# Attention in units of four heads: probabilities added over key tiles on GpSimd and VectorE, one product with ones per half

## Chip, cores and metric

One core of one Trainium2 chip. The metric is device time in microseconds for one execution; lower is better. Median of three runs before: 922.83 us (920.47 to 927.64).

## What is computed

One transformer block on x of shape (2, 1024, 512) in float32: layer norm, causal attention with 16 heads of 32 and a linear position bias (ALiBi), projection, layer norm and residual; then a mixture of eight experts (top 2) with a shared expert, again between norms. The change touches attention:

```python
scores = jnp.einsum('bqhd,bkhd->bhqk', q, k) / 32
bias = slopes[:, None, None] * (pos[None, :] - pos[:, None])
scores = jnp.where(causal, scores + bias, finfo.min)
attn = jax.nn.softmax(scores, axis=-1)
out = jnp.einsum('bhqk,bkhd->bqhd', attn, v).reshape(B, S, H)
x = x + layernorm(out @ w_proj + b_proj)
```

## The kernel before, in words

The engines' programs are written out by hand, with semaphores between them; each engine runs its list in order. Three phases follow each other: QKV in four chunks of 512 rows, attention, and the rest by a list (`PLAN`) of small units, then the experts.

Attention has `STEPS` = 8 steps, one for each batch and group of four heads. Two things run together in step `it`: the row maxima of step `it` and the softmax products of step `it - 1`.

- *Maxima.* TensorE (`max_scores`, L1556) multiplies 128 queries of a head with all keys up to them: 32 units a step, 128 to 1024 keys wide, 96 rows in the contraction (high and low parts). VectorE (`row_max`, L1156) adds an ALiBi table to the scores in PSUM and takes the maximum in one instruction (L1165). GpSimd makes the table, one for each head (`alibi_table`, L826). A unit waits until the maximum two units earlier is taken. After the last, VectorE forms the shifts (L1176), TensorE transposes them (L1675), ScalarE and VectorE split them into a high and a low row (L984, L1183), and two DMAs put these into rows 96 and 97 of the query tile (`store_rows`).
- *Softmax products.* `SCORE_UNITS` (L114) has 24 units a step: a pair of heads, a half of the queries (`qc`), a tile of 128 keys (`j`). TensorE forms scores with keys on the partitions (`scores_of`, L1623; on the diagonal a product with `future` masks), ScalarE takes the exponential into `probs` (`exps`, L965; three buffers of two heads), and TensorE multiplies them with the values and with a tile of ones, 32 columns each (`values_of`, L1638): four products with `tile_position` side by side in the array, accumulated over the key tiles. So sums of probabilities come from TensorE. ScalarE copies values and sums out (`copy_out`, L990).

`pe_step` (L1678) sets the order: scores of unit v, values of unit v - 1, then the maxima units that `spread_maxima` (L120) gives to v. The last step has no maxima; it carries the projection of the first chunk instead (`project_first`, L1656, at units 6, 7, 9, 10).

SyncE's queue carries the loads and stores: `load_pair` (L571) fetches queries and keys for two heads once the values two steps earlier are through; `store_pair` sends sums and values out, VectorE inverts the sums (`invert_sums`, L1231), `store_recips` stores them, and GpSimd multiplies the heads with them at the projection (`normalise_heads`, L865). The shared expert's weights are split by GpSimd (L877) and VectorE (`split_low`, L1253) during the last step.

## Time and profile before

| | |
|---|---|
| median of three runs | 922.83 us |
| profiled execution, own time | 923.38 us |
| its span | 921.5 us |
| mean granted TensorE clock | 0.946 |
| TensorE, VectorE, ScalarE, GpSimd busy | 87%, 51%, 42%, 26% |

A busy share is over the whole span. TensorE's matmuls are pipelined and their ends are modelled, so busy times of neighbouring groups overlap. The granted clock is a share of full speed (1.0 is 2.4 GHz, 0.5 is 1.2 GHz).

### The profile page before, as it was taken

Reading aid. Unit: us, or ns where it says so; the run is one execution under the profiler, and the core shown is the slowest. Engines: PE = TensorE matmul, PEld = TensorE weight load, DVE = VectorE, ACT = ScalarE, POOL = GpSimd, SP = SyncE. Lnnn points to the kernel's source line nnn. Section 1 sums busy time; section 2 is a strip of 40 time slices with the busy share of each in tenths; the row PEclk is TensorE's granted clock in tenths of the full one; section 3 lists DMA queues with packets and bytes.
Section 4 is the critical chain, followed back from the end, with each engine's and each line's share of the span. In section 5 each row is a group of like instructions: output and inputs, shape, how many; then the busy total and the mean of one; then the engine's idle time right before and its main releaser. Section 6 shows DMA issues by size and latency. Waiting matters only on the chain. (4 is left out here: it accounts for less than half of the span.)

```text
span 921.5 us, 15471 instructions
## 1 busy us (share of the span) xinstructions
PE 800.5 (87%) x4674; PEld 489.9 (53%) x4674; DVE 473.3 (51%) x1161; ACT 391.0 (42%) x714; POOL 238.8 (26%) x202
## 2 busy tenths in 40 slices
PE   4999999589999999999999897969796859899874
PEld 3877876334444444444444342455555647577642
DVE  5544438556564646465656125373737516444066
ACT  5122221146555565656565537244445524344011
POOL 4700023314122222222222112033433420000660
PEclk9999999789999999999999999979798879999987
DMA  9999966453443434344444403433531328974364
GB/s 289 258 283 274 361 163 226 119 112 92 95 93 95 94 95 92 93 92 94 92 93 126 139 19 104 148 109 135 184 117 64 115 69 206 252 205 112 103 212 164
DMA packets 108877, 133.34 MB, mean 145 GB/s; under 512 B 51920, under 2 KB 70992, under 8 KB 107792
## 3 DMA queue, kind: packets, MB, share of 16 engines
q1 hardware_dynamic: 93088, 112.87, 42.9%
q0 software_dynamic: 15728, 19.73, 9.8%
q8 instruction: 29, 0.48, 0.2%
q14 instruction: 32, 0.26, 0.1%
HBM read 84.54 MB, written 50.59 MB: 147 GB/s over the span
## 5 line engine op out<-in xcount | busy, mean ns | idle before, releaser
L976 ACT ACTIVATE probs<-ps,key_bias 128x512 f32<-128x512 f32 (+3 forms) x384 | 201.5, 577 | 162.0 <-PE ps L1634 111.7
L1165 DVE CUSTOM_DVE_ANT_0 ps<-ps,alibi 128x1024 f32<-128x1024 f32 (+7 forms) x256 | 190.9, 779 | 149.3 <-PE ps L1565 145.3
L830 POOL TENSOR_SCALAR alibi<-rel_b,slp 128x1024 f32<-128x1024 f32 x32 | 91.2, 2852 | 318.4 <-DVE rowmax L1165 228.2
L1651 PE MATMUL ps<-probs,ones 128*32 128x512 f32 (+3 forms) x768 | 164.8, 504 | 0.0
L1651 PE MATMUL ps<-probs,v_st 128*32 128x512 f32 (+3 forms) x768 | 164.8, 504 | 0.0
L1565 PE MATMUL ps<-k_st,q_st 96*128 96x512 f32 (+3 forms) x384 | 113.8, 387 | 22.4 <-DVE rowmax L1165 13.8
L1631 PE MATMUL ps<-q_st,k_st 98*128 98x512 f32 (+3 forms) x384 | 126.6, 395 | 7.4 <-ACT probs L976 3.6
L1565 PEld LDWEIGHTS ps<-k_st,q_st 96*128 96x128 f32 x384 | 63.6, 192 | 114.3 <-DVE rowmax L1165 83.3
L1631 PEld LDWEIGHTS ps<-q_st,k_st 98*128 98x128 f32 x384 | 72.2, 196 | 44.8 <-ACT probs L976 31.3
L1774 PE MATMUL ps<-xsT,w13r 128*128 128x256 bf16 (+1 forms) x552 | 70.3, 288 | 14.9 <-DMA xsT<-rows_by_expert 14.9
L1774 PEld LDWEIGHTS ps<-xsT,w13r 128*128 (+1 forms) x552 | 59.8, 111 | 27.8 <-issue 16.6
L912 POOL DMA_INDIRECT res_t<-results_by_tile,result_c x32 | 30.9, 967 | 124.2 <-DMA results_by_tile<-ro 111.4
L1634 PE MATMUL ps<-future,identb 128*128 128x128 bf16 x256 | 58.4, 234 | 0.0
L1552 PE MATMUL ps<-xT_hi_a,wqkv_hi 128*128 128x512 f32 x128 | 50.8, 397 | 4.3 <-DVE xT_lo_a L1147 4.3
L1466 DVE TENSOR_TENSOR gr<-sil,ps 128x256 bf16<-128x256 f32 (+1 forms) x69 | 28.5, 419 | 48.7 <-ACT sil L1055 48.5
L1055 ACT ACTIVATE sil<-ps 128x256 f32<-128x256 f32 (+1 forms) x69 | 26.4, 383 | 62.8 <-PE ps L1774 61.3
L871 POOL TENSOR_TENSOR att_c<-att_c,rec_c 128x512 f32<-128x512 f32 x16 | 23.5, 1489 | 107.1 <-DMA rec_c<-one_over_sums 107.1
L1552 PE MATMUL ps<-xT_lo_a,wqkv_hi 128*128 128x512 f32 x128 | 50.1, 392 | 0.0
L1552 PE MATMUL ps<-xT_hi_a,wqkv_lo 128*128 128x512 f32 x128 | 50.0, 390 | 0.0
L1651 PEld LDWEIGHTS ps<-probs,v_st 128*32 128x32 f32 x768 | 31.1, 108 | 32.8 <-issue 20.5
L1800 PE MATMUL ps<-wp_c,att_c 128*128 128x512 f32 x96 | 43.8, 611 | 4.6 <-POOL att_c L871 4.6
L950 ACT ACTIVATE qk_out<-ps,bqk_a 128x512 fp32r<-128x512 f32 x32 | 22.0, 690 | 60.2 <-PE ps L1552 40.9
(181 smaller groups left out, 1192.8 us busy)
## 6 DMA issues: line engine op xcount, KB each, us to landing
qk_split<-qk_out SPq DMA_DIRECT2D x32, 512.0 KB, 8.5
q_st<-qk_split SPq DMA_DIRECT2D x48, 256.0 KB, 4.4
k_st<-qk_split SPq DMA_DIRECT2D x48, 256.0 KB, 6.2
results_by_tile<-ro SPq DMA_DIRECT2D x23, 256.0 KB, 2.4
w13r<-in_w POOLq DMA_DIRECT2D x16, 352.0 KB, 33.0
x_a<-in_x SPq DMA_DIRECT2D x4, 1024.0 KB, 8.2
v_rows<-v_out SPq DMA_DIRECT2D x16, 256.0 KB, 3.8
v_st<-v_rows SPq DMA_DIRECT2D x16, 256.0 KB, 6.7
```

The costliest lines, as they stand in the source:

```text
L830: pool.tensor_scalar(alibi[h % 2][:, :], rel_b[:, :], slp[par][:, h:h + 1], None, ALU.mult).then_inc(b_alibi, 1)
L912: pool.indirect_dma_start(out=res_t[c % 2][:, k, t, :], out_offset=None, in_=ro_d[:, :], in_offset=bass.IndirectOffsetOnAxis(result_c[:, c ...
L976: act.activation(probs[:, v % 3, e, 0:width], ps[:, score_bank(v, e), 0:width], ACT.Exp, bias=key_bias[par][:, 2 * pair + e, j - 4 * qc + ...
L1165: dve.tensor_tensor_reduce(scores, scores, alibi[h % 2][:, S - width:S], 1.0, -3e38, ALU.add, ALU.max, rowmax[:, h, i:i + 1]).then_inc(b_m ...
L1466: dve.tensor_tensor(gr[0:r, s % 2, m, :], sil[0:r, n % 4, :], ps[0:r, 4 + n % 4, TS:2 * TS], ALU.mult).then_inc(e_gr, 1)
L1552: last = pe.matmul(dst, lhsT, rhs, start=start and n == 0, stop=stop and n == len(terms) - 1)
L1565: last = pe.matmul(ps[:, max_bank(u) + c // 512, 0:w], q_st[par][0:96, h, i * P:(i + 1) * P], k_st[par][0:96, h, c:c + w], start=True, sto ...
L1631: last = pe.matmul(ps[:, score_bank(v, e), 0:width], k_st[par][0:98, h, j * P:(j + 1) * P], q_st[par][0:98, h, q0:q0 + width], start=True, ...
L1634: last = pe.matmul(ps[:, score_bank(v, e), 0:P], identb[:, :], future[:, :], start=False, stop=True)
L1651: last = pe.matmul(ps[row:row + HD, 6 + g % 2, q0 - CH * qc:CH], lhsT, probs[:, v % 3, e, 0:width], start=j == 0, stop=j == 4 * qc + 3, ti ...
L1774: last = pe.matmul(ps[0:r, 4 + n % 4, k * TS:(k + 1) * TS], w13r[:, bass.ds(e, 1), k, d, m * P:m * P + r] .rearrange("p o n -> p (o n)"), ...
L1800: last = pe.matmul(ps[:, at + t % 2, :], att_c[:, g, t * P:(t + 1) * P], wp_c[:, g, :], start=g == 0, stop=g == GROUPS - 1)
```

## The change

- **Units of four heads.** 12 units a step (`UNITS`): half of the queries and key tile, all four heads. Scores use three banks in turn; `values_of` multiplies with the values only, four heads side by side, into one bank.
- **Sums.** The exponentials of a half's first key tile (j = 0) go into `totals`, the others into `probs` (two buffers of four heads). `add_probs` adds each of them to `totals`: heads 0 to 2 on GpSimd, head 3 on VectorE (in the last step head 0 on GpSimd, 1 to 3 on VectorE). When a half is complete, `sum_of` multiplies its `totals` with ones, once; VectorE copies the result to `raw_s`, and DMAs take it on. A buffer of `probs` is written again only after its values and both adds.
- **Position term.** Rows 96 to 99 of queries and keys now hold it in the contraction of the maxima: keys have 1, 1, position, position (`load_key_rows`, once), queries 0, 0 and the slope in two parts (one more DMA for each half). The row maximum adds a mask that is the same for every head, so GpSimd makes no table. The scores of the softmax use rows 0 to 97, as before; `store_rows` overwrites rows 96 and 97 of the queries.
- **Order.** The maxima go by width. 12 of the next step's 32 (the narrowest) are taken ahead in units 9 to 11, the others in units 0 to 7; maxima, sums and the shift's transposition share two pairs of banks in turn (`Turns`). `pe_step` puts a unit's first turn between the third and the fourth score.
- **Loads.** By halves of columns instead of pairs of heads, each once the scores that read the half are through.
- **Behind attention.** The last step's second sum is a unit of the `PLAN`, its inversion another; `split_low` stands behind the wait for the last values; tiles have new places.

The core of the diff:

```diff
-SCORE_UNITS = [(pair, qc, j) for pair in range(2) for qc in range(2) for j in range(4 * qc + 4)]
-MAX_UNITS = [(h, i) for h in range(4) for k in range(QT // 2) for i in (QT - 1 - k, k)]
+UNITS = [(qc, j) for qc in range(2) for j in range(4 * qc + 4)]
+MAX_UNITS = [(h, i) for i in range(QT) for h in range(4)]
...
+SHIFT_AT = 8
+SUM_AT = (6, 2)
+MAX_AT = {0: range(12, 16), 1: range(16, 18), 2: range(18, 20), 3: range(20, 21), 4: range(21, 24),
+          5: range(24, 27), 6: range(27, 30), 7: range(30, 32)}
+AHEAD_AT = {9: range(0, 4), 10: range(4, 8), 11: range(8, 12)}
...
-PROJ_AT = [6, 7, 9, 10]
-ROOTS_AT = [17, 22]
+PROJ_AT = [4, 5, 7, 8]
+ROOTS_AT = [11, 12]
...
-PLAN = [("proj", 1, 0), ("tr", 0, 0), ("tr", 0, 1), ("hilo", 0), ("proj", 1, 1), ("gate", 0),
+PLAN = [("proj", 1, 0), ("sums",), ("tr", 0, 0), ("tr", 0, 1), ("hilo", 0), ("invert",),
+        ("proj", 1, 1), ("gate", 0),
...
-            probs = place(a, "probs", [P, 3, 2, CH], F32)
-            raw = place(a, "raw", [P, 2, HALVES, CH], F32)
+            totals = place(a, "totals", [P, 2, 4, CH], F32)
+            probs = place(a, "probs", [P, 2, 4, CH], F32)
+            raw = place(a, "raw", [P, HALVES, CH], F32)
+            raw_s = place(a, "raw_s", [P, CH], F32)
...
+            def sp_step(it, par, more=True):
+                first = isinstance(it, int) and it == 1
+                if not first:
+                    store_att(it - 2, 1)
+                load_values(it, par)
+                if not first:
+                    store_sums(it - 2, 1)
                 if more:
+                    sp.wait_ge(b_shift, it)
+                    sp.wait_ge(b_kbias, it)
+                    load_slopes(it + 1, 1 - par)
+                    sp.wait_ge(b_st, 4 * ((it - 1) * NS + GROUP_LAST[0] + 1))
+                    load_queries(it + 1, 1 - par, 0)
+                store_att(it - 1, 0)
+                if not first:
+                    store_recips(it - 2)
+                store_sums(it - 1, 0)
+                if more:
+                    sp.wait_ge(b_st, 4 * ((it - 1) * NS + GROUP_FIRST[1] + CH // P))
+                    load_keys(it + 1, 1 - par, 0)
                 store_rows(it, par)
                 if more:
+                    sp.wait_ge(b_st, 4 * it * NS)
+                    load_half(it + 1, 1 - par, 1)
...
-                pool.tensor_scalar(alibi[h % 2][:, :], rel_b[:, :], slp[par][:, h:h + 1], None,
-                                   ALU.mult).then_inc(b_alibi, 1)
+            def add_probs(it, v, heads):
+                g, a = UNITS[v][0], ADDED.index(v)
+                _, width = span_of(v)
+                wait_alone(pool, b_exp, 4 * (it * NS + v) + heads)
+                if v == GROUP_FIRST[g] + 1:
+                    wait_alone(pool, b_pv, it * NS + GROUP_FIRST[g] + 1)
+                else:
+                    wait_alone(pool, b_added, it * NA + a)
+                total = totals[:, g, 0:heads, CH - width:CH]
+                pool.tensor_tensor(total, total, probs[:, a % 2, 0:heads, 0:width], ALU.add
+                                   ).then_inc(b_added, 1)
...
                 if v == 0:
                     act.wait_ge(b_kbias, it + 1)
+                if j == 0:
+                    into = totals[:, qc, :, :]
+                    if not (isinstance(it, int) and it == 0):
+                        act.wait_ge(b_total, 2 * it - 1 + qc)
+                else:
+                    a = ADDED.index(v)
+                    into = probs[:, a % 2, :, :]
...
+                    if a >= 2 or not (isinstance(it, int) and it == 0):
+                        act.wait_ge(b_added, it * NA + a - 1)
+                        act.wait_ge(b_added_v, it * NA + a - 1)
...
-                    alibi[h % 2][:, S - width:S], 1.0, -3e38, ALU.add, ALU.max,
+                    mask_b[:, S - width:S], 1.0, -3e38, ALU.add, ALU.max,
...
+            def add_probs(it, v, heads):
+                g, a = UNITS[v][0], ADDED.index(v)
+                _, width = span_of(v)
+                dve.wait_ge(b_exp, 4 * (it * NS + v) + 4)
...
+                total = totals[:, g, heads:4, CH - width:CH]
+                dve.tensor_tensor(total, total, probs[:, a % 2, heads:4, 0:width], ALU.add
+                                  ).then_inc(b_added_v, 1)
...
+            def dve_step(it, par, turns):
                 for v in range(NS):
-                    if v == 8 and not (isinstance(it, int) and it < 2):
+                    if v == SHIFT_AT:
+                        shifts(it, par)
+                    if v == SHIFT_AT + 1:
+                        shift_low(it, turn_bank(turns.slot(("shift",), par)))
+                    for item in turns.items[v][:1]:
+                        dve_turn(it, par, turns, item)
+                    add_behind(it, v)
+                    if v == 5 and not (isinstance(it, int) and it == 1):
                         invert_sums(it - 2)
...
+                    for item in turns.items[v][1:]:
+                        dve_turn(it, par, turns, item)
...
-                                     q_st[par][0:96, h, i * P:(i + 1) * P],
-                                     k_st[par][0:96, h, c:c + w], start=True, stop=True)
+                    last = pe.matmul(ps[:, at + c // 512, 0:w],
+                                     q_st[par][0:100, h, i * P:(i + 1) * P],
+                                     k_st[par][0:100, h, c:c + w], start=True, stop=True)
...
-                    for row, lhsT in ((HD * e, v_st[par][:, j, HD * h:HD * (h + 1)]),
-                                      (64 + HD * e, ones[:, :])):
-                        last = pe.matmul(ps[row:row + HD, 6 + g % 2, q0 - CH * qc:CH], lhsT,
-                                         probs[:, v % 3, e, 0:width], start=j == 0,
-                                         stop=j == 4 * qc + 3, tile_position=(0, row))
+                source = totals[:, qc, :, :] if j == 0 else probs[:, ADDED.index(v) % 2, :, :]
+                for h in range(4):
+                    last = pe.matmul(ps[HD * h:HD * (h + 1), OUT_BANK, CH - width:CH],
+                                     v_st[par][:, j, HD * h:HD * (h + 1)], source[:, h, 0:width],
+                                     start=j == 0, stop=j == 4 * qc + 3, tile_position=(0, HD * h))
...
+            def sum_of(it, g, at):
+                pe.wait_ge(b_added, it * NA + (3, NA)[g])
+                pe.wait_ge(b_added_v, it * NA + (3, NA)[g])
+                for h in range(4):
+                    last = pe.matmul(ps[HD * h:HD * (h + 1), at, :], ones[:, :], totals[:, g, h, :],
+                                     start=True, stop=True, tile_position=(0, HD * h))
...
+                    for h in range(3):
+                        score_of(it - 1, v, 1 - par, h)
+                    for item in items[:1]:
+                        pe_turn(it, par, turns, item, loads)
+                    score_of(it - 1, v, 1 - par, 3)
+                    if v == 0 and not first:
+                        values_of(it - 2, NS - 1, par)
+                    elif v:
...
                         values_of(it - 1, v - 1, 1 - par)
...
+                    for item in items[1:]:
+                        pe_turn(it, par, turns, item, loads)
```

## Rows read from the trace of the kernel before

**Rows 1.** The page, its first line and its first part.
```profile
span 921.5 us, 15471 instructions
...
PE 800.5 (87%) x4674; PEld 489.9 (53%) x4674; DVE 473.3 (51%) x1161; ACT 391.0 (42%) x714; POOL 238.8 (26%) x202
```
**Rows 2.** Table by stretch: six middle steps, their sum and mean.
```profile
core 0: us, PE busy (x) PEld busy (x) DVE busy (x) ACT busy (x) POOL busy (x), PEclk, DMA share, GB/s
228.20:276.00 47.80, 46.06 (x323) 22.01 (x323) 26.96 (x71) 27.56 (x53) 12.57 (x9) 0.96 0.40 91
276.00:322.60 46.60, 44.63 (x324) 21.49 (x323) 26.89 (x72) 27.40 (x53) 12.60 (x9) 1.00 0.40 93
...
415.60:463.70 48.10, 46.19 (x323) 22.10 (x323) 26.98 (x71) 27.43 (x53) 12.60 (x9) 0.96 0.39 89
...
sum 282.10, PE 270.56 PEld 129.97 DVE 161.36 ACT 164.72 POOL 75.00; mean PE 45.09 PEld 21.66 DVE 26.89 ACT 27.45 POOL 12.50
```
**Rows 3.** The same table for L1651 alone, one step.
```profile
core 0: us, PE busy (x) PEld busy (x), PEclk, DMA share, GB/s
276.00:322.60 46.60, 20.41 (x192) 3.99 (x192) 1.00 0.40 93
```
**Rows 4.** Timeline, TensorE, first maximum of step 1.
```profile
186.68 1.33 PE L1565 MATMUL ps<-k_st,q_st 96*128 96x512 f32 x3 [7.35 <-DMA k_st<-qk_split]
```
**Rows 5.** Table by stretch, columns as in rows 2: step 1, last step, later phase.
```profile
180.50:228.20 47.70, 39.78 (x262) 19.26 (x263) 25.22 (x66) 22.56 (x43) 12.18 (x5) 0.89 0.53 116
517.00:573.00 56.00, 49.77 (x302) 20.41 (x301) 17.32 (x38) 31.87 (x59) 8.89 (x7) 1.00 0.35 107
700.00:760.00 60.00, 42.03 (x240) 31.84 (x241) 24.22 (x93) 27.69 (x48) 22.11 (x21) 0.80 0.27 84
```
**Rows 6.** The last step, L1666 alone, columns as in rows 3.
```profile
517.00:573.00 56.00, 14.77 (x32) 5.75 (x32) 1.00 0.35 107
```
**Rows 7.** Timeline, TensorE: scores, a round of values in two passes, next maxima.
```profile
start us, us, engine line op out<-in xcount [idle before <-releaser]
...
409.28 0.64 PE L1631 MATMUL ps<-q_st,k_st 98*128 98x512 f32 x2
409.85 0.62 PE L1651 MATMUL ps<-probs,v_st 128*32 128x512 f32 x1
...
410.30 0.59 PE L1651 MATMUL ps<-probs,v_st 128*32 128x512 f32 x1
...
410.84 0.62 PE L1565 MATMUL ps<-k_st,q_st 96*128 96x512 f32 x2
```
**Rows 8.** One line of the kernel, GpSimd multiply: duration ns min/median/max.
```profile
L871 POOL TENSOR_TENSOR att_c<-att_c,rec_c x16: 1258/1278/4189, 498.4 to 656.6; 128x512 f32<-128x512 f32 x16
```
**Rows 9.** Groups of instructions by form: busy, mean ns, idle before.
```profile
L976 ACT ACTIVATE probs<-ps,key_bias 128x512 f32<-128x512 f32 x192 | 121.4, 684 | 79.8 <-PE ps L1631 50.2 <-PE ps L1634 29.5
...
L830 POOL TENSOR_SCALAR alibi<-rel_b,slp 128x1024 f32<-128x1024 f32 x32 | 91.2, 2852 | 318.4 <-DVE rowmax L1165 228.2 <-DMA slp<-in_slopes 90.1
...
L1303 DVE TENSOR_TENSOR x_c<-y_c,x_c 128x512 f32<-128x512 f32 x16 | 10.0, 687 | 0.4
...
L842 POOL TENSOR_SCALAR key_bias<-pos_b,slp 128x8 f32<-128x8 f32 x32 | 9.3, 309 | 19.2 <-ACT probs L976 19.2
```
**Rows 10.** Timeline, VectorE and GpSimd, three places.
```profile
463.43 1.44 DVE L1176 SCALAR_TENSOR_TENSOR shift<-pos_b,slp,rowmax 128x8 f32<-128x8 f32 x4
463.60 2.85 POOL L830 TENSOR_SCALAR alibi<-rel_b,slp 128x1024 f32<-128x1024 f32 x1 [6.24 <-DVE rowmax L1165]
...
510.01 0.64 DVE L1176 SCALAR_TENSOR_TENSOR shift<-pos_b,slp,rowmax 128x8 f32<-128x8 f32 x4
...
571.75 3.15 DVE L1255 TENSOR_TENSOR s_lo<-s_raw,s_hi 128x1408 fp32r<-128x1408 f32 x2
571.84 5.41 POOL L871 TENSOR_TENSOR att_c<-att_c,rec_c 128x512 f32<-128x512 f32 x2 [4.60 <-DMA rec_c<-one_over_sums]
```
**Rows 11.** DMA issues: count, KB each, median us from issue to landing.
```profile
k_st<-qk_split SPq DMA_DIRECT2D x48, 256.0 KB, 6.2
...
sums<-raw SPq DMA_DIRECT2D x32, 4.0 KB, 5.9
```
**Rows 12.** One line of the kernel, SyncE's issue of a load: duration ns min/median/max.
```profile
L579 SPq DMA_DIRECT2D k_st<-qk_split x48: 316/396/1518, 128.9 to 472.2; - x48
```

More of the change, by code:

```diff
@@ L200 @@
         ("hid", 3, 2), ("experts",)]
-SEATED = [u for u in PLAN if u[0] in ("tr", "proj", "gate", "logits", "hid", "rank", "count")]
+SEATED = [u for u in PLAN if u[0] in ("sums", "tr", "proj", "gate", "logits", "hid", "rank", "count")]
 ROOTS = [(0, 0), (0, 1)] + [u[1:] for u in PLAN if u[0] == "root"]
@@ L265, in build @@
         ones_b = place(ctx, "ones_b", [P, P], BF16)
-        empty = place(ctx, "empty", [P, 1, D], BF16)
+        sums = place(ctx, "sums", [P, HD], F32)
+        recips = place(ctx, "recips", [P, HD], F32)
         pos_b = place(ctx, "pos_b", [P, 16], F32)
@@ L897, in _ @@
                     wait_alone(pool, c_ghi, c * MT + m + 1)
+                    if c == 0 and m == 0:
+                        for n in range(2):
+                            wait_alone(pool, att_stored[n], 16 * STEPS)
+                        wait_alone(pool, sums_in, 16 * 8 * STEPS)
                     if c:
@@ L1638, in values_of @@
[L1638 to L1654 removed]
+            pe.wait_ge(future_in_place, 16)
@@ new lines, in score_of @@
+            def score_of(it, v, par, h):
+                qc, j = UNITS[v]
+                q0, width = span_of(v)
+                at = score_bank(v, h)
+                if not (4 * v + h < 3 and isinstance(it, int) and it == 0):
+                    pe.wait_ge(b_exp, 4 * (it * NS + v) + h - 2)
+                last = pe.matmul(ps[:, at, 0:width], k_st[par][0:98, h, j * P:(j + 1) * P],
+                                 q_st[par][0:98, h, q0:q0 + width], start=True, stop=P * j != q0)
+                if P * j == q0:
+                    last = pe.matmul(ps[:, at, 0:P], identb[:, :], future[:, :],
+                                     start=False, stop=True)
+                last.then_inc(b_st, 1)
@@ new lines, in pe_turn @@
+            def pe_turn(it, par, turns, item, loads):
+                at = turn_bank(turns.slot(item, par))
+                evacuated(it, turns.before(item))
+                if item[0] == "max":
+                    _, u, ahead = item
+                    if u == 0:
+                        pe.wait_ge(b_in[(par + ahead) % 2][0], 16 * 7 * loads[ahead])
+                    if u == SMALL:
+                        pe.wait_ge(b_in[(par + ahead) % 2][1], 16 * 7 * loads[ahead])
+                    max_scores(it + ahead, u, (par + ahead) % 2, at)
+                elif item[0] == "sum":
+                    sum_of(it - item[2], item[1], at)
+                else:
+                    transpose_shifts(it, at)
@@ L1681, in pe_step @@
+            def pe_step(it, par, turns, loads):
+                first = isinstance(it, int) and it == 1
+                if first:
                     pe.wait_ge(b_init, 1)
-                    pe.wait_ge(b_rows_init, 1)
+                    pe.wait_ge(b_krows, 16 * 4)
+                    pe.wait_ge(b_shlo, 1)
                 pe.wait_ge(b_rows, 32 * it)
                 for v in range(NS):
-                    if not maxima and v in PROJ_AT:
+                    items = turns.items[v] if turns else []
+                    if turns is None and v in PROJ_AT:
```

573 lines of the change are left out of this document (322 added, 251 removed).

## The prediction

> **What bounds the kernel now.** I read the page's first lines, then the table by stretch, then single instructions. TensorE is busy 87% of the 921.5 us span, the next engine 51% [rows 1]; that is a mean over different stages, and the change sits in one of them. Attention runs in eight steps (batch × group of four heads). Cut at the moments when a step's maxima are complete, the six middle steps take 282.1 us, 47.0 each, and in each of them TensorE is busy for 44.6 to 46.1, VectorE 26.9, ScalarE 27.5, GpSimd 12.6 [rows 2]. So TensorE sets the pace, although its busy time counts modelled ends that overlap. Of it 20.4 us a step are the products of probabilities with values and with ones [rows 3]. The first step loses time to a load (TensorE waits 7.35 us for keys) [rows 4], and the last step (517 to 573) takes 56.0 us because 14.8 us of projection are put into it [rows 5, 6].
>
> **Products with ones: removed.** One round of values before is four 32-column products side by side (two heads, values and ones), in two passes, since each float32 product has two records. The passes of a 512-wide round start 0.45 us apart (409.85, 410.30) and the next matmul follows 0.54 later [rows 7]: 0.45/512 = 0.88 ns a column and pass. A step has 24 rounds, twelve 512 wide and four each of 384, 256 and 128: 9216 columns, 9216 × 2 × 0.88 = 16.2 us. After, a round holds four heads' values: 12 rounds, 4608 columns, plus two 512-wide rounds with ones: 5632 columns, 9.9 us. That saves 6.3. By busy time it is 20.4 − 10.2 − 2 × 1.04 (0.45 + 0.59) [rows 7] = 8.1. I take 7.0 a step. Scores and maxima keep their counts; 100 rows in the contraction in place of 96 change no column, so nothing.
>
> **Adds on GpSimd.** Per step ten units (all but j = 0) are added, 4 × 512 + 2 × (384 + 256 + 128) = 3584 columns a head, three heads here: 10752. The trace has no wide two-input add; the nearest row is 1278 ns for 512 columns [rows 8]. Scaled whole: 2.5 ns a column, 26.8 us. With a fixed part of 0.3 (an 8-column operation takes 309 ns, rows 9): (1278 − 300)/512 = 1.9 ns, 20.5 + 3 = 23.5 us. Upper end by the 1024-column table, 2852 ns or 2.79 a column: 30.0. I take 25, since the 512-column row is the same operation. The alibi tables go: 4 × 2.85 = 11.4 [rows 9]. GpSimd thus has some 26 us with its four key biases, under the step. But it now stands in the chain: probabilities have two buffers, so the exponentials of a unit wait for the add two units earlier. A 512-wide unit costs GpSimd 3 × 512 × 1.9 + 300 = 3.2 to 3.8 us. Plus one VectorE add that excludes it (0.69) that is 3.9 to 4.5, against 4 × 0.68 = 2.7 on ScalarE (rows 9) and, on TensorE, four scores at 0.32 (two in 0.64), 1.0 of values and two or three products for maxima of 0.5, 3.3 to 3.8 [rows 7]. Four such units follow each other (qc = 1, j = 1 to 4). Late there: 0 to 5 us a step; I take 2, as the small units behind let GpSimd catch up.
>
> **Adds on VectorE.** One head, ten adds at 687 ns for 512 [rows 9], 3584 columns: 4.8; two copies of sums out of PSUM, 1.4. VectorE comes to 26.9 + 6.2 = 33 us, under TensorE's 40, if it is not held up. The mask in place of alibi is the same instruction, so nothing.
>
> **The shared path.** An add with two SBUF operands on VectorE meets one on GpSimd. The rows show exclusion both ways: GpSimd's multiply at 571.84, two in 5.41 instead of 2.55, stood behind two VectorE subtractions that began at 571.75 and lasted 3.15; and the four shift operations, 0.64 with GpSimd idle at 510.01, took 1.44 when the alibi operation began at 463.60 [rows 10]. The held one waited 0.80 and was through long before that 2.85 us operation ended. The maxima read one operand from PSUM and one from SBUF; for them I count no hold. So an add of VectorE waits between 0 and the whole GpSimd add (3.8); I take 0.6, three quarters of the nearest row because GpSimd is busy about 60% of the step and an add is ready when its rival on GpSimd runs. That is 6 us on VectorE, 39 in all: just under the step. Queued behind such an add are the maxima of that unit, which TensorE's turn after next waits for. Here the Trainium skill weighs in: "GPSIMD Engine Reference", § 1 Specifications, says that GpSimd's SBUF interfaces are shared with VectorE, with contention for VectorE instructions with two SBUF inputs; "Advanced Engine Details and Errata", § VectorE Performance Modes, names only 2-port instructions. The subtraction with two inputs of rows 10 bears out the first. By the second alone the 6 us would be zero; by neither is the length of a hold given, which is the first rival's question.
>
> **Loads.** Queries and keys come in halves of columns. The second half is issued when all scores of a step are read, seven DMAs of 0.4 us issue, the last landing 6.2 us after its issue [rows 11, 12]: 9 us; the maxima that need it (u = 16) come in the unit after next, by the unit times above some 7.5 us later. The first half's keys have a like margin at unit 9. I take 1.0 a step, bounds 0 and 3. The sums' DMAs (5.9 us, rows 11) end in reciprocals used a batch later: nothing while that slack holds, up to 4 us once behind the last step, where VectorE's inversion now stands in the plan.
>
> **Sum.** A step: 47.0 − 7.0 + 2.0 + 1.0 + 0.5 (half clock, third rival) = 43.5. The twelve maxima taken ahead come on top in step 1 and are missing in step 7, which cancels; in step 1 the load for the maxima starts earlier and the rows for the scores later, by about the same 2 us. Seven steps: −24.5. Last step: rounds −8; its first adds on GpSimd stand behind the heads' normalisation and come some 3 late, made up from the 6 us that TensorE waits there (56.0 − 49.8, rows 5): −8. Behind and ahead of attention (sums in the plan, the weight split moved behind the last values, larger maxima at the end of the first phase): +2, bounds −4 and +6. Together −30.5 on the profiled execution's 923.4, which is 0.6 above the median of the runs shown: 892.
>
> **Rivals.** (1) *Slower: the hold lasts the whole GpSimd add.* For it: GpSimd's multiply did wait out two complete subtractions [rows 10]; against it the 0.80. Adds of 25 us a step, met after about 1.1 us of a maximum each: 25 − 10 × 1.1 = 14 us of VectorE held. 33 + 14 = 47, and with the three-us margin that TensorE now has over its busy time, 50: 7 × 3 = +21, the last step at 0, +2: 946. It decides from a mean hold of about 1.4 us an add, where VectorE's 33 + 14 equals the old step. (2) *Lighter TensorE, same step.* GpSimd's chain takes the place: at 2.79 ns a column a wide unit takes 4.3 + 0.7 = 5.0, four of them 20, 5 more than TensorE's four rounds of 3.8; step 43.5 − 2 + 5 = 46.5; 7 × −0.5, last step −4, +2: 918. (3) *The clock.* Where TensorE is busy 83% the granted clock was 0.89 (180.5 to 228.2), where 70%, 0.80 [rows 5], and the two steps at 0.96 took 47.8 and 48.1 instead of 46.5 [rows 2]: 1.4 us for 0.04. In the new step TensorE is busy for 37 of 43; at 0.89 that is 2.75 × 1.4 = 3.9, step 46.9: 917. The Trainium skill, "TensorE: Matmul & The Clock Gate", § HAM oscillation, says that waits between groups of matmuls drop the clock to half rate; the rows agree in kind, and attention's steps at 95% busy stayed at 0.96 or above. I take 0.5 us. (4) *More gain.* If adds, loads and clock all hide, the step is 40: 7 × −7 − 10 + 2: 866. For it: GpSimd is idle 70% of a step.
>
> **Chances.** Forecast 0.45 (878 to 908 alone), (4) 0.18, (2) 0.12, (3) 0.07, (1) 0.18. About 1%, 9 us, is what can be told from no change. Faster by more: forecast and (4) and a little of (2), 0.66; within: 0.17; slower: 0.17. Range 862 to 932: through (4), (2), (3), and up to the point where (1) begins to decide.
>
> **What would show it.** Right: steps of 42 to 45 us, TensorE's values and sums at 12 us a step, VectorE's adds near 1.2 us instead of 0.69, exponentials waiting for GpSimd's adds in units 8 to 10. Wrong: VectorE adds of 3 us (rival 1), a clock under 0.9 in attention (3), a wide GpSimd add above 4 us (2), or TensorE waiting for loads above 3 us a step.

## The result and the profile after

The changed kernel takes 1039.3 us (median of ten runs, 1029.8 to 1045.1) against 922.8 (ten runs): a ratio of 1.123, 95% interval 1.118 to 1.128. It is slower by 12%, where 892 us were forecast, and lies outside the range of 862 to 932. The profiled execution's span is 1040.1 us. The page's first lines, to be set beside [rows 1]:

```profile
span 1040.1 us, 14132 instructions
...
PE 847.1 (81%) x4034; PEld 520.9 (50%) x4034; DVE 583.1 (56%) x1257; ACT 381.6 (37%) x697; POOL 327.3 (31%) x248
```

TensorE has 640 matmuls fewer and is busy 47 us longer. The steps are cut as before, at the first shift operation (L1251 now). Of the 118.6 us, 5.3 lie ahead of attention, 4.4 in step 1, 15.5 behind the start of the last step's exponentials, and 93.4 in the six middle steps: 282.1 us in [rows 2], 375.5 here. The table by stretch of the changed kernel, columns named in its first line:

```profile
core 0: us, PE busy (x) PEld busy (x) DVE busy (x) ACT busy (x) POOL busy (x), PEclk, DMA share, GB/s
237.60:302.30 64.70, 54.44 (x241) 26.77 (x241) 39.56 (x82) 26.90 (x52) 26.34 (x14) 0.67 0.27 68
...
368.20:427.90 59.70, 47.82 (x241) 23.53 (x241) 38.63 (x83) 26.32 (x52) 26.09 (x14) 0.80 0.30 74
427.90:490.60 62.70, 53.42 (x241) 27.29 (x241) 38.87 (x82) 27.10 (x52) 26.97 (x14) 0.66 0.27 68
...
sum 375.50, PE 309.84 PEld 154.06 DVE 236.65 ACT 159.82 POOL 158.48; mean PE 51.64 PEld 25.68 DVE 39.44 ACT 26.64 POOL 26.41
```

Read two things. No engine fills the step: VectorE 39.4 and GpSimd 26.4 of 62.6, and TensorE 51.6. And the granted clock has fallen from 0.96 to 1.00 down to 0.66 to 0.81. The clock has two levels, 2.4 GHz (1.00) and 1.2 (0.50), so a mean of 0.66 over 62.7 us is 2 × 0.34 × 62.7 = 43 us at the lower one. TensorE's 51.6 us are thus in good part less work done at a lower clock.

The groups of the same stretch, for L1773 and L1782 (values, ones; [rows 3] before), VectorE's and GpSimd's adds:

```profile
L1773 PE MATMUL ps<-probs,v_st 128*32 128x512 f32 (+3 forms) x480 | 66.5, 637 | 0.0
L1773 PE MATMUL ps<-totals,v_st 128*32 128x512 f32 x96 | 19.5, 898 | 0.0
L1782 PE MATMUL ps<-totals,ones 128*32 128x512 f32 x96 | 18.9, 870 | 22.3 <-DVE rowmax L1241 22.3
...
L1322 DVE TENSOR_TENSOR totals<-totals,probs 128x512 f32<-128x512 f32 (+3 forms) x60 | 77.6, 1294 | 0.1
...
L903 POOL TENSOR_TENSOR totals<-totals,probs 128x1536 f32<-128x1536 f32 (+3 forms) x60 | 151.2, 2520 | 217.0 <-ACT probs L1054 121.0 <-PE ps L1773 94.4 <-POOL totals L903 1.6
```

GpSimd's adds take 151.2 / 6 = 25.2 us a step and values with sums 17.5. VectorE's adds take 1.29 us on average, 21 of 60 over 0.9; the exponentials wait for them, and no wait of theirs in these steps is put down to GpSimd's adds. ScalarE's waits for VectorE's adds, us in all, times, and the longest:

```profile
ACT probs L1054 <- DVE totals L1322: 25.1, 8, 3.9
```

One of these adds on the timeline, with what follows it:

```profile
412.36 3.44 POOL L903 TENSOR_TENSOR totals<-totals,probs 128x1536 f32<-128x1536 f32 x1 [0.18 <-POOL totals L903]
...
412.38 3.97 DVE L1322 TENSOR_TENSOR totals<-totals,probs 128x512 f32<-128x512 f32 x1
416.27 1.22 DVE L1241 CUSTOM_DVE_ANT_0 ps<-ps,mask_b 128x1024 f32<-128x1024 f32 x1
...
417.80 1.94 PE L1782 MATMUL ps<-totals,ones 128*32 128x512 f32 x8 [4.28 <-DVE rowmax L1241]
...
420.49 1.84 ACT L1054 ACTIVATE probs<-ps,key_bias 128x512 f32<-128x512 f32 x3 [8.32 <-PE ps L1758]
```

VectorE's add began 0.02 us behind GpSimd's and waited it out whole: 412.36 + 3.44 = 415.80, and then its own 0.55 or so. The maxima queued behind it, TensorE stood 4.28 us for their banks, ScalarE 8.32 us for scores, and the sums that came next took 1.94 us at half clock, where e16 below has 1.06 at full. This was my first theory, the *hold*: a VectorE operation that meets one of GpSimd in SBUF waits until that one is through, and what is queued behind it waits too. The experiments show that it is one part of three. The other theories were the *clock* (lighter TensorE work with more waits is granted a lower clock, and that is a loss by itself), *GpSimd's chain* (exponentials wait for its adds) and the *order* (units, turns and loads cost the time).

### The profile page after: what moved, and what is told of

It is laid out like the page before. It is cut to its first block and busy times, and to the rows that moved or that the text cites. A ratio compares the mean times of both kernels' runs of the same rounds, so it can differ in the third digit from the quotient of the medians.

```text
span 1040.1 us, 14132 instructions
## 1 busy us (share of the span) xinstructions
PE 847.1 (81%) x4034; PEld 520.9 (50%) x4034; DVE 583.1 (56%) x1257; ACT 381.6 (37%) x697; POOL 327.3 (31%) x248
## 5 line engine op out<-in xcount | busy, mean ns | idle before, releaser
L903 POOL TENSOR_TENSOR totals<-totals,probs 128x1536 f32<-128x1536 f32 (+6 forms) x80 | 188.0, 2350 | 294.1 <-ACT probs L1054 161.4
L1241 DVE CUSTOM_DVE_ANT_0 ps<-ps,mask_b 128x128 f32<-128x128 f32 (+7 forms) x256 | 192.8, 772 | 151.2 <-PE ps L1692 144.9
L1054 ACT ACTIVATE probs<-ps,key_bias 128x512 f32<-128x512 f32 (+3 forms) x320 | 161.9, 559 | 240.5 <-PE ps L1761 132.6
L1758 PE MATMUL ps<-q_st,k_st 98*128 98x512 f32 (+3 forms) x384 | 164.5, 496 | 23.3 <-DMA q_st<-shift_lo 12.8
L1692 PE MATMUL ps<-k_st,q_st 100*128 100x512 f32 (+3 forms) x384 | 144.8, 458 | 31.5 <-DVE rowmax L1241 25.8
L1692 PEld LDWEIGHTS ps<-k_st,q_st 100*128 100x128 f32 x384 | 80.3, 236 | 120.6 <-DVE rowmax L1241 63.4
L1322 DVE TENSOR_TENSOR totals<-totals,probs 128x512 f32<-128x512 f32 (+6 forms) x80 | 107.4, 1343 | 22.3 <-ACT probs L1054 14.8
L1773 PE MATMUL ps<-probs,v_st 128*32 128x512 f32 (+3 forms) x640 | 86.1, 621 | 0.0
L1054 ACT ACTIVATE totals<-ps,key_bias 128x512 f32<-128x512 f32 x64 | 40.5, 687 | 35.0 <-PE ps L1761 19.5
L1968 PE MATMUL ps<-wp_c,att_c 128*128 128x512 f32 x96 | 45.2, 626 | 8.8 <-POOL att_c L926 8.8
L1761 PEld LDWEIGHTS ps<-future,identb 128*128 128x128 bf16 x256 | 31.7, 124 | 35.0 <-issue 28.3
```

What stands on the lines that cost most here:

```text
L903: pool.tensor_tensor(total, total, probs[:, a % 2, 0:heads, 0:width], ALU.add).then_inc(b_added, 1)
L1054: act.activation(into[:, h, 0:width], ps[:, score_bank(v, h), 0:width], ACT.Exp, bias=key_bias[par][:, h, j - 4 * qc + 4:j - 4 * qc + 5], ...
L1241: dve.tensor_tensor_reduce(scores, scores, mask_b[:, S - width:S], 1.0, -3e38, ALU.add, ALU.max, rowmax[:, h, i:i + 1]).then_inc(b_max, 1)
L1322: dve.tensor_tensor(total, total, probs[:, a % 2, heads:4, 0:width], ALU.add).then_inc(b_added_v, 1)
L1692: last = pe.matmul(ps[:, at + c // 512, 0:w], q_st[par][0:100, h, i * P:(i + 1) * P], k_st[par][0:100, h, c:c + w], start=True, stop=True)
L1758: last = pe.matmul(ps[:, at, 0:width], k_st[par][0:98, h, j * P:(j + 1) * P], q_st[par][0:98, h, q0:q0 + width], start=True, stop=P * j != q0)
```

## The experiments

"Step" is the mean of the six middle steps of the profiled run, "clock" its granted clock there. "Filled" kernels issue some score products twice. e1, e2, e3, e6 and e16 are single runs, and the other times are medians of two to ten. Runs of one kernel lie up to 15 us apart (the changed one: 1029.8 to 1045.1), once 24 (e9 and e12 together), so a difference of a few us between single runs is not clear of noise.

| kernel | time, us | step | clock |
|---|---|---|---|
| before | 922.8 | 47.0 | 0.99 |
| before, filled (e14) | 950.4 | 50.4 | 1.00 |
| before, lighter (e12) | 937.9 | 49.1 | 0.88 |
| before, lighter, refilled (e13) | 929.1 | 47.8 | 0.96 |
| changed, no adds, short loads (e16) | 958.8 | 51.4 | 0.83 |
| changed, no adds (e1) | 965.5 | 53.0 | 0.83 |
| the same, filled (e6) | 972.3 | 51.5 | 0.94 |
| VectorE's adds alone (e3) | 981.0 | 54.9 | 0.79 |
| GpSimd's adds alone (e2) | 1015.4 | 59.6 | 0.76 |
| GpSimd all, shifts on ScalarE (e10) | 1001.1 | 55.3 | 0.80 |
| the same, filled (e15) | 1029.3 | 58.7 | 0.79 |
| GpSimd all heads (e4) | 1011.9 | 57.1 | 0.77 |
| the same, shifts with one SBUF tensor (e8) | 1015.8 | 57.6 | 0.76 |
| VectorE all heads (e17) | 1011.7 | 59.0 | 0.77 |
| changed | 1039.3 | 62.6 | 0.72 |
| changed, filled (e5) | 1038.1 | 62.1 | 0.76 |
| changed, first rows earlier (e11) | 1040.5 | 63.5 | 0.70 |
| VectorE's add first (e7) | 1062.3 | 63.8 | 0.68 |

**The adds, one engine at a time: e1, e2, e3.** Taken out by leaving out the loops that call the adds, and the waits on them:

```diff
-                for v in ADDED:
-                    add_probs(it - 1, v, heads)
...
-                    add_behind(it, v)
...
-                dve.reciprocal(recips[:, :], sums[:, :]).then_inc(b_rec, 1)
+                dve.tensor_scalar(recips[:, :], sums[:, :], 1.0, None, ALU.add).then_inc(b_rec, 1)
```

> Left out: the adds over key tiles on both engines (the product with ones sees the first key tile alone; where the sums were inverted, 1 is added, so that nothing divides by zero). Everything else of the changed kernel stays: order, buffers, loads, shifts. Step means the mean of the six middle steps (62.6 us in the changed kernel, 47.0 before). Hold theory (VectorE's add waits out GpSimd's add and TensorE stands behind it): without adds the step falls to 41 to 45 us at a granted clock of 0.95 or more, time 900 to 925 us. Clock theory (lighter, gappier TensorE work drops the clock by itself): step 54 us or more, clock 0.70 to 0.85, time 980 us or more. Order theory (units of four heads, turns, shift chain and loads cost it): step 57 us or more, time over 1000 us. GpSimd-chain theory (exponentials wait for GpSimd's adds): as the hold theory here.

> Left out: VectorE's add (head 3); GpSimd keeps its adds for heads 0 to 2; 1 added instead of the inversion. Hold theory: GpSimd's 25 us stay beside the rest, step within 3 us of the kernel without adds, 43 to 47 us, clock 0.93 or more, time 910 to 940 us. GpSimd-chain theory: step 57 us or more, as in the changed kernel, time over 1000 us, exponentials waiting for GpSimd's adds. Clock theory: step 54 us or more, clock under 0.85.

> Left out: GpSimd's adds (heads 0 to 2); VectorE keeps its add for head 3; 1 added instead of the inversion. Hold theory: VectorE's adds take 0.69 us for 512 columns and 5 us a step, step 43 to 47 us, clock 0.93 or more, time 905 to 935 us. A theory by which VectorE's own load or queue order costs the time (adds ahead of maxima, hold or no hold): step 55 us or more, time over 980 us. Clock theory: step 54 us or more, clock under 0.85.

All three missed the hold theory's numbers, and in all three the clock is in the range of the clock theory (0.83, 0.76, 0.79). Its step, 54 us or more, came in e2 and e3. In e1 it did not: 53.0 us and 965.5 us lie between the ranges of the two theories, and below those of the order theory. e2's step and time are also those of the GpSimd-chain theory, and e3's time lies in the range of the theory of VectorE's own queue order, with its step 0.1 us short of it. Without any add, 965.5 us is still 5% above before. So more than a third of the loss needs no add: 42.7 of 116.5 us. VectorE's adds alone add 15.5 us (hardly more than runs of one kernel differ), GpSimd's alone 50, both together 74: some 8 us beyond their sum, which single runs do not show to be more than noise. In e3 nothing can be held, and the mean add is 527 ns instead of 1294:

```profile
L1314 DVE TENSOR_TENSOR totals<-totals,probs 128x512 f32<-128x512 f32 (+3 forms) x60 | 31.6, 527 | 0.1
```

In the changed kernel VectorE is thus held 77.6 − 31.6 = 46 us in six steps, 7.7 a step. Why GpSimd's adds alone cost so much shows in e2's timeline around a shift:

```profile
473.77 3.46 POOL L903 TENSOR_TENSOR totals<-totals,probs 128x1536 f32<-128x1536 f32 x1 [2.92 <-ACT probs L1053]
...
476.01 4.84 DVE L1250 SCALAR_TENSOR_TENSOR shift<-pos_b,slp,rowmax 128x8 f32<-128x8 f32 x4
477.41 3.42 POOL L903 TENSOR_TENSOR totals<-totals,probs 128x1536 f32<-128x1536 f32 x1 [0.18 <-POOL totals L903]
480.90 0.10 PEld L1799 LDWEIGHTS ps<-ident,shift 128*32 128x32 f32 x1 [5.52 <-DVE shift L1250]
```

The exponentials wait little for GpSimd (3.6 us of e2's waits between 250 and 500), so it is not the GpSimd-chain theory as it was put. Four operations on eight columns, 0.64 us by themselves, took 4.84: the first waited for one add of GpSimd, the last for the next. TensorE stood 5.5 us for them, in e1 1.2. The hold has moved from VectorE's adds to its shifts, which also read two SBUF operands.

**GpSimd for all heads, and the shift out of its way: e4, e8, e10.**

```diff
-            def pool_step(it, heads=3):
+            def pool_step(it, heads=4):
...
-                    add_behind(it, v)
```

> GpSimd adds all four heads, VectorE none; nothing is left out of the result. GpSimd's work rises from 25 to some 34 us a step, a wide add from 3.4 to 4.6 us. Hold theory: no two adds meet, so the step falls to 46 to 51 us at a clock of 0.9 or more, time 925 to 965 us. GpSimd-chain theory: longer than the changed kernel, over 1040 us. Clock theory: step 54 us or more, time 980 us or more, clock under 0.85.

1011.9 us, ratio 1.093 (1.088 to 1.099): faster than the changed kernel, so the chain theory falls; but step 57.1 at a clock of 0.77, far outside the hold theory's range and inside the clock theory's. One shift operation takes 2.9 us in each step instead of 0.21.

> As the kernel in which GpSimd adds all heads (1012 us, step 57.1), and the four shift operations of VectorE, which read two SBUF operands and of which one took 2.88 us there behind a GpSimd add (0.22 without), become eight with one SBUF tensor each (the slope times the half's offset comes as a scalar from the key-bias table, made eight columns wider). Hold theory in the form that only two-SBUF-operand instructions are held: each takes 0.2 us, the chain is about 1.5 us shorter a step, step 54 to 56 us, time 988 to 1004 us. Hold of any SBUF read: one of them still takes over 2 us and the time stays at 1008 to 1020 us. Clock theory: a small part of the above, time 1000 to 1015 us, as the clock stays near 0.85.

1015.8 us, ratio 1.103 (1.098 to 1.108): nothing gained. One of the eight one-input operations still took 2.8 us, so the hold is not limited to operations with two SBUF operands. Then the shift on ScalarE:

```diff
+                        last = act.activation(shift[:, h, own], rowmax[:, h, own], ACT.Identity, scale=-1.0,
+                                              bias=key_bias[par][:, h, 8 + TT * half:9 + TT * half])
```

> GpSimd adds all heads (1012 us, step 57.1) and the shifts are computed on ScalarE (eight small operations), so that VectorE has nothing left between its maxima that reads SBUF alone. Hold theory: the shift's hold of 2.65 us a step goes, TensorE's wait there of 4 us falls to about 2, step 53 to 55.5 us, time 985 to 1003 us. Theory that the hold matters little once the clock is low: step 56.5 us or more, time 1005 to 1020 us.

1001.1 us, ratio 1.087 (1.083 to 1.092), step 55.3, as the hold theory has it. The steps differ by 1.8 us from e4, but e10's profiled run is the fastest of its four (994.0) and e4's the slowest of its four (1017.1); by the medians, 10.8 us, the shift's hold is worth some 1.5 us in each of seven steps. With no add or shift held any more, the step is 2.3 us above the kernel without adds and 8.3 above before; a median run of e10 is 7 us longer than the profiled one, so 2 to 3 us is the closer statement.

**Other orders: e7, e17.** In e7 GpSimd's add waits for VectorE's of the same unit (`wait_alone(pool, b_added_v, it * NA + a + 1)` ahead of it).

> GpSimd's add of a unit waits until VectorE's add of that unit is done; the same adds, all of the result. Hold theory: VectorE's adds no longer start under a GpSimd add of the same unit, they fall from 1.3 us on average to 0.6 to 0.9, TensorE's waits for maxima shrink, step 56 to 60 us, time 1000 to 1025 us. Theory that GpSimd's place in the chain costs the time: its adds begin later by VectorE's queue, step 63 to 68 us, time 1040 to 1080 us.

VectorE's adds are free there (527 ns, none over 0.7 us), and yet 1062.3 us, ratio 1.152 (1.147 to 1.157), step 63.8, in the range of the theory of GpSimd's place in the chain. GpSimd now waits 159 us for VectorE in six steps. I read e7 and the changed kernel together so: the adds of one unit do not run side by side, and whichever goes second makes the chain late.

> VectorE adds all four heads, GpSimd none; nothing is left out of the result, and nothing can be held. By the rate of its one-head adds (0.69 us for 512 columns) VectorE has some 19 us more a step than without adds, 48 us with its maxima. Theory that the hold and GpSimd's place in the chain are what the adds cost: step 54 to 58 us, time 980 to 1015 us. Theory that any adds between VectorE's maxima make TensorE's turns late: step 60 us or more, time 1025 us or more.

1011.7 us, ratio 1.095 (1.086 to 1.104), step 59.0: between the two theories in step, inside the hold's range in time. VectorE's 2048-column add takes 2.29 us, as long in the maxima's way as many a hold. e4, e10 and e17 agree: on one engine the adds cost some 27 us less than on two, and 38 with the shifts moved as well (e10).

**The clock: e5, e6.** The fill:

```diff
+                if h in (0, 1):
+                    pe.matmul(ps[:, at, 0:width], k_st[par][0:98, h, j * P:(j + 1) * P],
+                              q_st[par][0:98, h, q0:q0 + width], start=True, stop=True)
```

> The changed kernel with the score products of heads 0 and 1 issued twice into the same bank (the first is overwritten): 24 more TensorE products a step, about 7.7 us at full clock, 15 at half. Nothing is left out of the result. Clock theory (TensorE, lighter and waiting more often, is granted half clock for 214 of the 375 us of the six middle steps, and that is a loss by itself): the granted clock rises above 0.90 and the step falls from 62.6 to 54 to 60 us, time 985 to 1025 us. Theory that the waits set the time and the clock only follows (hold, maxima, loads): the added work comes on top or hides in waits, step 62 to 75 us, time 1036 to 1130 us.

> The kernel without adds (965 us, step 53.0, half clock for 106 of 318 us) with the same 24 doubled products a step; left out as there. Clock theory: clock 0.95 or more, step 50 to 54 us, time 945 to 972 us, although TensorE does 7.7 us more a step. Waits alone: step 59 us or more, time over 1005 us.

e6 is close to what the clock theory has in the middle steps: clock 0.94 (0.95 or more was expected), step 51.5 against 53.0, with more TensorE work. Its total, 972.3, is at the top of the theory's range (945 to 972), because step 1 takes 67 us there against 56 in e1. The rise of the clock is clear and the shorter step is not: six steps of 50.5 to 53.5 us against 50.0 to 57.2, in single runs. e5 goes against the clock theory: 1038.1 us, ratio 1.126 (1.122 to 1.129), step 62.1, in the range of the theory that the waits set the time, with steps from 53.3 (at clock 0.96) to 69.1 (0.66). The added work cost nothing, but the clock came only to 0.76; why the fill does not bring it back here is not shown.

**Lighter work without anything else of the change: e9, e12, e13, e14.** In the kernel before, five of twelve rounds of values and ones are cut to 128 columns, and in e13 and e14 the scores of the same key tiles are issued twice:

```diff
+                        n = P if (qc, j) in ((0, 1), (1, 1), (1, 2), (1, 3), (1, 5)) else width
-                        last = pe.matmul(ps[row:row + HD, 6 + g % 2, q0 - CH * qc:CH], lhsT,
-                                         probs[:, v % 3, e, 0:width], start=j == 0,
+                        last = pe.matmul(ps[row:row + HD, 6 + g % 2, CH - n:CH], lhsT,
+                                         probs[:, v % 3, e, width - n:width], start=j == 0,
...
+                    if (qc, j) in ((0, 1), (1, 1), (1, 2), (1, 3), (1, 5)):
+                        pe.matmul(ps[:, score_bank(v, e), 0:width], k_st[par][0:98, h, j * P:(j + 1) * P],
+                                  q_st[par][0:98, h, q0:q0 + width], start=True, stop=True)
```

> The kernel BEFORE, with five of the twelve rounds of values and ones of each two heads and half narrowed to 128 columns (left out: the other columns of those key tiles; 1 added where the sums were inverted). TensorE loses 3328 of 9216 columns a step, about 7.4 us, as much as the change was to take from it; no add, wait, buffer or order of the changed kernel is in it. Clock theory: lighter work alone loses the clock, granted 0.75 to 0.92 in attention, step 42.5 to 46 us instead of 47.0, time 880 to 918 us. Theory that the clock falls only where the changed kernel's waits make TensorE stand: the clock stays at 0.95 or more and the step is 39 to 41 us, time 860 to 878 us.

> The lighter kernel before again (7.4 us a step of TensorE's values and ones left out; two runs gave 917.4 and 936.7 us), for an interval. Clock theory: 905 to 937 us, clock 0.88 to 0.94. If the two runs were an accident: 860 to 880 us.

> The lighter kernel before, with the score products of the same five key tiles issued twice into the same bank: 9216 columns, about 7.7 us of TensorE a step are put back, none of it used (left out as in the lighter one). Clock theory: the clock returns to 0.96 or more, the step to 46.5 to 48 us, time 915 to 930 us, so that 7.7 us of work a step costs nothing or less than nothing. Theory that columns set the time: 7 to 8 us a step above the lighter kernel, 965 us or more.

> Control: the kernel before, complete, with the same doubled score products. TensorE is at full clock there and paces the step, so by every theory the 7.7 us come on top: step 53 to 55 us, time 970 to 990 us.

e9's two runs gave 917.4 and 936.7 us (the second with a step of 50.0, where the clock theory had 42.5 to 46), so it was repeated as e12: 937.9 us, ratio 1.014 (1.008 to 1.020). Of six runs of the lighter kernel one is faster than before and five are slower. So taking work from TensorE did not shorten the kernel. Steps of e12:

```profile
233.46:278.71 45.25, 40.97 (x323) 21.83 (x321) 26.67 (x70) 27.45 (x54) 12.55 (x8) 0.96 0.43 96
278.71:330.25 51.54, 47.01 (x323) 24.79 (x321) 26.77 (x71) 27.80 (x54) 12.56 (x8) 0.83 0.36 84
```

The same instructions take 45 us at 0.96 and 51.5 at 0.83; before took 46.5 to 48.1 [rows 2]. Even the best of e12's six steps is only 1.3 us shorter than the best of before: TensorE, 41.0 busy, stands for 4.3 us of it, and stood for some 2 of the step in rows 2. TensorE's waits for maxima in attention, before and in the lighter kernel (e9):

```profile
PE ps L1565 <- DVE rowmax L1165: 10.8, 15, 1.1
...
PE ps L1565 <- DVE rowmax L1165: 21.5, 39, 1.1
```

e13 puts unused work back and costs nothing: 929.1 us, ratio 1.008 (1.004 to 1.011), as the clock theory has it. Its steps alternate between two kinds:

```profile
278.88:325.08 46.20, 43.48 (x342) 24.84 (x341) 26.66 (x70) 27.51 (x54) 12.56 (x8) 1.00 0.41 94
325.08:374.68 49.60, 46.61 (x342) 26.16 (x341) 26.79 (x70) 27.70 (x54) 12.56 (x8) 0.93 0.38 87
```

It lies 8.8 us under e12, but with e9's runs counted to e12's that gain is not clear of their spread. The control e14 costs 27 us, ratio 1.029 (1.024 to 1.035), at full clock throughout:

```profile
333.10:383.71 50.61, 48.70 (x348) 24.77 (x341) 26.85 (x70) 27.52 (x54) 12.55 (x8) 1.00 0.38 85
```

So the same fill costs 27 us where TensorE is at full clock and nothing where it is not. The clock theory's times for e12 and e14 were missed, since both sizes were set too high: the narrowed rounds went from 20.3 to 14.7 us at full clock (5.6, not 7.4), and the fill lengthened TensorE's busy time by 48.6 − 45.1 = 3.5 us (not 7.7), which is what e14's step grew by.

**GpSimd all, filled: e15.**

> GpSimd adds all heads, shifts on ScalarE (1001 us, step 55.3, half clock 22 us a step), with the score products of heads 0 and 1 doubled (7.7 us a step at full clock). Clock theory: half clock falls under 12 us a step and the step to 51 to 54.5 us, time 970 to 1000 us. Waits alone: step 58 us or more, time 1020 us or more.

A miss for the clock theory: 1029.3 us, ratio 1.115 (1.108 to 1.122), step 58.7, clock 0.79 as without the fill (0.80). Where adds sit in the chain, here and in e5, the fill does not bring the clock back, and here it comes on top (3.4 us a step).

**Loads: e16.** From the third step on, the second half's loads bring 8 columns:

```diff
+                if half and not (isinstance(it, int) and it < 2):
+                    cols = slice(CH, CH + 8)
```

> The kernel without adds (965 us, step 53.0, TensorE waits 3.6 us a step for keys), in which the six loads of the second half's queries and keys bring 8 columns instead of 512 from the third step on (left out: the other columns, stale ones are used; and what the kernel without adds leaves out). If the 3.9 us a step by which it lies above the lighter kernel before (49.1) are loads: step 47.5 to 50 us, time 932 to 950 us, no wait for keys. If they are waits for maxima in the turns of two banks: step 52 us or more, time 958 us or more.

958.8 us, step 51.4, just under the second bound: loads are some 1.6 us a step and the rest stays. e1 and e16 have the same mean clock, 0.83, and the same TensorE busy time, 45.2 and 45.1 us a step, so the difference lies in TensorE's waits; keys still cost it 1.2 us a step here. Its steps are the clearest rows of the study:

```profile
278.74:334.18 55.44, 48.84 (x241) 24.82 (x241) 27.80 (x72) 26.84 (x53) 1.18 (x4) 0.75 0.21 51
...
388.18:443.45 55.27, 48.83 (x241) 24.83 (x241) 27.81 (x73) 26.86 (x53) 1.16 (x4) 0.75 0.20 50
443.45:488.51 45.06, 38.48 (x241) 20.00 (x241) 27.80 (x73) 25.51 (x52) 1.16 (x4) 1.00 0.25 63
```

Again the same 241 matmuls: 45.06 us at 1.00, 55.4 at 0.75. TensorE stands for 6.6 us in both (55.44 − 48.84, 45.06 − 38.48); the whole difference of ten microseconds is its busy time, at two clocks. How the clock falls, in stretches of 3 us of the slow step:

```profile
277.00:280.00 3.00, 1.82 (x10) 0.89 (x9) 1.93 (x6) 1.84 (x3) 0.00 (x0) 1.00 0.41 82
280.00:283.00 3.00, 2.13 (x16) 0.86 (x14) 0.28 (x1) 2.26 (x5) 0.00 (x0) 1.00 0.82 193
283.00:286.00 3.00, 2.06 (x13) 0.90 (x13) 0.42 (x3) 0.68 (x2) 0.00 (x0) 0.94 0.03 8
286.00:289.00 3.00, 2.65 (x14) 2.14 (x18) 1.26 (x7) 1.49 (x4) 0.00 (x0) 0.50 0.01 3
```

TensorE waits for the shift (1.2 us) and for keys (1.7), stands for a third of this stretch, and is then held at 0.50 for some 28 us, to 313. At the same place of the step from 443 it stood nearly as long (for the shift 1.2 us, for keys 1.2) and the clock stayed:

```profile
443.00:446.00 3.00, 1.86 (x12) 0.71 (x13) 1.33 (x7) 1.95 (x4) 0.00 (x0) 1.00 0.77 204
446.00:449.00 3.00, 1.82 (x13) 1.06 (x16) 0.36 (x2) 1.84 (x4) 0.00 (x0) 1.00 0.31 69
449.00:452.00 3.00, 2.50 (x20) 1.50 (x12) 1.09 (x7) 1.16 (x4) 0.00 (x0) 1.00 0.00 0
```

**Step 1: e11.** `store_rows(0, 0)` moved ahead of `load_key_rows(1)` and `load_half(1, 1, 0)`.

> The changed kernel, with the first step's shift rows written ahead of the loads for step 1 in SP's queue. If their place behind nine load DMAs makes TensorE wait (12.9 us idle before the first scores, which begin at 192.8 instead of 177.8), the first scores begin 7 to 10 us earlier and step 1 takes 50 to 54 us instead of 58.8: 1029 to 1035 us. If the loads or the half clock bind there instead: 1037 to 1042 us.

1040.5 us, ratio 1.129 (1.123 to 1.134): nothing, in the range in which loads or the half clock bind. The first scores began at 184.1 as expected, 8.7 us earlier, but TensorE then waited 5.6 us for keys; step 1 fell from 58.8 to 56.3, and the steps behind took it back (63.5).

No version's median beats the kernel before.

## Why the prediction was wrong

**Busy times: right.** GpSimd's adds, 25 forecast, 25.2 measured, a wide one 3.2 to 3.8 against 3.49. VectorE 39 against 39.4; its adds "near 1.2" against 1.29. Values and sums, 12 us a step: 12.3 in e16's step at full clock (8.1 + 2.1 + 2.1). Loads 0 to 3: the changed kernel's TensorE waits 2.8 us for keys in all six steps; in e1, where no add hides them, at most (15.6 + 6.2) / 6 = 3.6 a step.

**The sum: wrong, at its first term and at that of the clock.** "TensorE sets the pace" held for the kernel before (e14: 3.5 us of work, 3.4 of time) and was carried over to one in which it no longer does. 47.0 − 7.0 = 40.0 is the forecast for lighter products alone. The measured ladder from there to 62.6, whose middle rungs are single runs (how many of e16's steps are at the lower clock, four of six, may differ in another run):

- 40.0 to 45.1, **waits at full clock**: e16's step at 1.00 is 45.06 with TensorE busy 38.48. It stands there for maxima (4.1 us), shift (1.2) and keys (1.2), against some 2 us before. e12's best step, 45.25, has none of the new order, so I put most of this down to taking work away. Priced at 0.
- 45.1 to 51.4, **half clock**: e16's mean against its step at 1.00, 6.3 us. This is the term "half clock +0.5". Rival 3 had 3.9 for it and a chance of 0.07; I took 0.5, because attention had stayed at 0.96 at 95% busy, and the change was to end that.
- 51.4 to 53.0, **loads**, 1.6 (e1 against e16): the term 1.0.
- 53.0 to 62.6, **the adds**, 9.6, clock losses included. This is "chain late +2" and the hold. Unheld on one engine they are 2 to 3 (e10), so 2 was near for that. The rest comes with the adds on two engines.

**The hold: its mean right, its price wrong.** 0.6 us an add was forecast, 0.77 measured (1.294 − 0.527). But the nearest row, 0.80, was the wrong kind: it was held behind a one-input operation and let go before that ended [rows 10]. Behind GpSimd's two-input add the wait is the rest of it, up to 3.3 us, on a third of the adds. I charged the mean to VectorE's load, where 39 fits under the step. It is paid in order: behind it stand maxima, behind them TensorE's turns, behind those scores and exponentials. Nothing was charged for the shifts either. They are held 4.2 us a step in e2, but not in the changed kernel, where they take 0.64 in every step: that omission cost nothing. And the exponentials were to wait for GpSimd's adds; they waited for VectorE's held ones, 25.1 us in six steps.

**The rivals.** (1) named the slower side and the whole hold, but its price was VectorE filling the step. VectorE is held 7.7 us a step, not 14, is busy for 39.4 of 62.6, and the point "a mean hold of about 1.4" was not reached: the result came without it. (2), GpSimd's chain at 46.5, has the place and not the size; e7 shows that lateness there does cost. (3) named the clock; 0.66 to 0.81 came instead of 0.89. Each was priced as if alone. I read them as feeding each other: a late add makes TensorE wait, the clock falls after waits, and the lower clock makes products late. The experiments moved them together and do not separate this from a plain sum.

The Trainium skill, "TensorE: Matmul & The Clock Gate", § A second HAM failure mode: psum-queue depth-cycling, describes brief idling between groups of products, as they cycle through PSUM banks, that makes the clock swing between its levels. e16's rows agree in kind, though the waits ahead of the fall are for the shift and for keys, and the price here was 10 us between two steps with the same matmuls.

**Start and end.** Start and step 1 cost 9.7 us, where 2 were allowed with all ends. The last step was to gain 8; from its start to the end 15.5 were lost: 427.0 us against 411.5. Without adds that stretch is 413.8 (e1), with VectorE's alone 415.2 (e3), with GpSimd's alone 422.2 (e2), with VectorE adding all heads 417.5, with GpSimd adding them 427.3 (e10) and 436.2 (e4). So much of the loss comes with GpSimd's adds, which stand behind its normalisation of the heads, and it was not "made up".

**Open:** why nearly the same waits lower the clock in one step and not in another (e16), why the fill brings the clock back in e6 and e13 and not in e5 and e15, and how the 9.6 us of the adds divide between hold, order and the clock that follows; each experiment moved all three. No run changes the new order of turns, on two pairs of banks, by itself.

## What to carry to other kernels

Where TensorE at full clock sets the pace, taking work from it was worth its columns only until the first waits showed, and nothing once those waits cost the clock. So cut a like amount of work from the kernel as it is (e12, an edit of a few lines) before building what would save it. Price a wait on an engine that runs its list in order by what stands behind it, not by the engine's load. And try a small sum on VectorE or GpSimd alone before splitting it over both: here either alone was cheaper.

## What was not expected of the hardware

- A VectorE add that met a two-input add of GpSimd waited to its end: 3.97 us instead of 0.69. So did an operation with a single SBUF tensor (2.8 us instead of 0.21 in e8); the maxima, whose scores come from PSUM, took 772 ns on average in the changed kernel and 774 without adds (e1). The Trainium skill, "SBUF — State Buffer", § Who interferes with whom, calls the ports that the two engines share an exclusive lock, which whoever issues first has for the whole instruction while the other blocks fully. These rows agree; the row of before does not, where the four shift operations were through 1.3 us into a 2.85 us operation of GpSimd [rows 10].
- With 5.6 us a step less for TensorE the kernel before was not faster: five of six runs were slower, the median of the last four by 1.4%. Unused products put back into it cost nothing, and in the complete kernel they cost 27 us.
